# Low-rank products by half columns in alternating banks, the first merge in halves, and half of the second table built behind the first two rows

### What does this kernel compute?

```python
B, S, D, F = 32, 128, 128, 512; R = 16; E = 8; ALPHA = 2.0
h = x @ wi.T + ALPHA * (x @ common_wi_a.T) @ common_wi_b.T
h += ALPHA * (x @ experts_wi_a[e].T) @ experts_wi_b[e].T      # e = expert of the row
h = relu(h)
o = h @ wo.T + ALPHA * (h @ common_wo_a.T) @ common_wo_b.T
o += ALPHA * (h @ experts_wo_a[e].T) @ experts_wo_b[e].T
out = x + o
```

### What does the change do?

The up corrections are multiplied by halves of 256 columns: the first halves of both rounds share the banks of the ups (and wi's), the second halves share the four others. Round 1's half product waits until round 0's half has been copied out of the same banks. Each half is copied by itself, two by ScalarE and two by VectorE. Their factors arrive in two transfers for each round, and the second down factors are issued after wi and the first two rows' x. The first round of down corrections runs chunk by chunk over four experts ahead of up 0, the second round behind up 1. Row 0's merged weights are made in halves, and up 0 begins after the first. ScalarE's four later copies of down corrections come behind relus 2, 4, 6 and 8 and no longer 1, 3, 5 and 7. Some waits that others imply are dropped, and the warm-up is 2944 columns long, which was 3328.

```diff
@@ -10,19 +10,21 @@
 SLOTS = 3
 OUT_BUFS = 4
 OUT_PAIRS = B // 2
-WARM_UP = (512,) * 6 + (256,)
+WARM_UP = (512,) * 5 + (384,)
 FIRST = 2
 EARLY = 16
+SLOT_SEEN = 13
 LOADED_AHEAD = 4
 PE_LOADED_AHEAD, PE_LOADED_FIRST = 12, 2
-COPY_BEHIND = (1, 3, 5, 7)
+ROUND_1_BEHIND = 1
+COPY_BEHIND = (2, 4, 6, 8)
 FROM_PSUM = 3
 HALF = F // 2
 FIRST_COPIES, LAST_COPY = (0, 3, 1), 2
 COPIES_BEFORE_UP = (1, 3, 4)
 
 
-def build(nc, xt_0, xt_1, xt_2, x_0, x_1, ids, wi_t, up_factors, down_factors, wo_t, out):
+def build(nc, xt_0, xt_1, xt_2, x_0, x_1, ids, wi_t, up_first, up_second, down_factors, wo_t, out):
     F32, I32 = mybir.dt.float32, mybir.dt.int32
     ALU, ACT = mybir.AluOpType, mybir.ActivationFunctionType
 
@@ -60,14 +62,15 @@
         wi_ps = bank("wi_ps")
 
         ids_in, wi_in, wo_in = sem("ids_in"), sem("wi_in"), sem("wo_in")
-        upf_in = [sem(f"upf_in{r}") for r in range(ROUNDS)]
+        upf_in = [[sem(f"upf_in{r}_{h}") for h in range(2)] for r in range(ROUNDS)]
         downf_in = [sem(f"downf_in{r}") for r in range(ROUNDS)]
         xt_in = [sem(f"xt_in{k}") for k in range(3)]
         x_in = [sem(f"x_in{k}") for k in range(2)]
 
-        w1_product, w2_product = sem("w1_product"), [sem(f"w2_product{e}") for e in range(E)]
+        w1_product, w2_product = sem("w1_product"), [sem(f"w2_product{r}") for r in range(ROUNDS)]
         up_product, down_product = sem("up_product"), sem("down_product")
-        w1_by_act, w1_by_dve = sem("w1_by_act"), sem("w1_by_dve")
+        w1_copied = [[sem(f"w1_copied{r}_{h}") for h in range(2)] for r in range(ROUNDS)]
         row_w1_made, hidden_made = sem("row_w1_made"), sem("hidden_made")
         w2_copied, w2_merged = sem("w2_copied"), sem("w2_merged")
         wi_copied = sem("wi_copied")
@@ -76,6 +79,16 @@
 
 
 
+        def half_bank(r, h, i):
+            return (up_ps + [wi_ps], low_ps)[h][i][:, r * HALF:(r + 1) * HALF]
+        def halves_made(r, h, i):
+            return (r * 2 + h) * TILES + i + 1
         def table_bank(e):
             return (up_ps + [wi_ps] + low_ps)[e]
 
@@ -84,11 +97,12 @@
         @block.sync
         def _(sp):
             for r in range(ROUNDS):
-                sp.dma_start(upf_sb[:, r, :], up_factors[r, :, :]).then_inc(upf_in[r], 16)
-            for r in range(ROUNDS):
-                sp.dma_start(downf_sb[:, r, :], down_factors[r, :, :]).then_inc(downf_in[r], 16)
+                sp.dma_start(upf_sb[:, r, 0:D + HALF], up_first[r, :, :]).then_inc(upf_in[r][0], 16)
+                sp.dma_start(upf_sb[:, r, D + HALF:D + F], up_second[r, :, :]).then_inc(upf_in[r][1], 16)
+            sp.dma_start(downf_sb[:, 0, :], down_factors[0, :, :]).then_inc(downf_in[0], 16)
             sp.dma_start(wi_sb[:, :], wi_t).then_inc(wi_in, 16)
             sp.dma_start(xt_sb[:, 0:FIRST, :], xt_0).then_inc(xt_in[0], 16)
+            sp.dma_start(downf_sb[:, 1, :], down_factors[1, :, :]).then_inc(downf_in[1], 16)
             sp.dma_start(wo_sb[:, :, :], wo_t).then_inc(wo_in, 16)
             sp.dma_start(xt_sb[:, FIRST:EARLY, :], xt_1).then_inc(xt_in[1], 16)
             sp.dma_start(xt_sb[:, EARLY:B, :], xt_2).then_inc(xt_in[2], 16)
@@ -110,7 +124,7 @@
 
 
             pool.wait_ge(wo_in, 16)
-            pool.wait_ge(row_w1_made, FROM_PSUM)
+            pool.wait_ge(row_w1_made, FROM_PSUM + 1)
             for n, e in enumerate((*FIRST_COPIES, LAST_COPY, *range(TILES, E))):
                 pool.wait_ge(w2_copied, n + 1)
                 pool.tensor_tensor(w2[:, e, :, :].rearrange("p c d -> p (c d)"), w2_raw[:, e, :],
@@ -120,15 +134,15 @@
         def _(act):
             act.dma_start(ids_sb[:, :], ids).then_inc(ids_in, 16)
 
-            for e in (0, 2, 4, 6):
-                act.wait_ge(w1_product, e + 1)
-                act.activation(w1[:, e, :], table_bank(e)[:, :], ACT.Copy).then_inc(w1_by_act, 1)
-            act.wait_ge(w1_by_dve, 3)
-            act.activation(w1[:, 7, HALF:F], table_bank(7)[:, HALF:F], ACT.Copy).then_inc(w1_by_act, 1)
+            for r in range(ROUNDS):
+                for h in range(2):
+                    for i in (0, 2):
+                        act.wait_ge(w1_product, halves_made(r, h, i))
+                        act.activation(w1[:, r * TILES + i, h * HALF:(h + 1) * HALF], half_bank(r, h, i),
+                                       ACT.Copy).then_inc(w1_copied[r][h], 1)
 
             def copy_w2(e):
-                act.wait_ge(w2_product[e], 1)
+                act.wait_ge(w2_product[e // TILES], e % TILES + 1)
                 act.activation(w2_raw[:, e, :], table_bank(e)[:, :], ACT.Copy, scale=ALPHA).then_inc(w2_copied, 1)
 
             def relu(j):
@@ -153,18 +167,21 @@
             def load_expert(j):
                 return dve.value_load(ids_sb[0:1, j:j + 1], min_val=0, max_val=E - 1)
 
-            def copy_w1(e, columns=F):
-                dve.wait_ge(w1_product, e + 1)
-                dve.tensor_copy(w1[:, e, 0:columns], table_bank(e)[:, 0:columns]).then_inc(w1_by_dve, 1)
             def make_row_w1(j):
                 if j == FROM_PSUM:
                     dve.wait_ge(wi_copied, 1)
-                if j >= SLOTS:
+                if j >= SLOT_SEEN:
+                    dve.wait_ge(hidden_made, j - SLOTS + 1)
+                elif j >= SLOTS:
                     dve.wait_ge(up_product, j - SLOTS + 1)
-                dve.scalar_tensor_tensor(
-                    out=row_w1[:, j % SLOTS, :], in0=w1[:, bass.ds(experts[j], 1), :].rearrange("p e f -> p (e f)"),
-                    scalar=ALPHA, in1=wi_sb[:, :] if j < FROM_PSUM else wi_ps[:, :], op0=ALU.mult, op1=ALU.add).then_inc(row_w1_made, 1)
+                for cols in (slice(0, HALF), slice(HALF, F)) if j == 0 else (slice(0, F),):
+                    dve.scalar_tensor_tensor(
+                        out=row_w1[:, j % SLOTS, cols],
+                        in0=w1[:, bass.ds(experts[j], 1), cols].rearrange("p e f -> p (e f)"), scalar=ALPHA,
+                        in1=wi_sb[:, cols] if j < FROM_PSUM else wi_ps[:, :], op0=ALU.mult, op1=ALU.add)\
+                        .then_inc(row_w1_made, 1)
                 if j + LOADED_AHEAD < B:
                     experts.append(load_expert(j + LOADED_AHEAD))
 
@@ -178,13 +195,14 @@
 
             dve.wait_ge(ids_in, 16)
             experts = [load_expert(j) for j in range(LOADED_AHEAD)]
-            copy_w1(1)
-            copy_w1(3)
-            copy_w1(7, HALF)
-            copy_w1(5)
+            for r in range(ROUNDS):
+                for h in range(2):
+                    for i in (1, 3):
+                        dve.wait_ge(w1_product, halves_made(r, h, i))
+                        dve.tensor_copy(w1[:, r * TILES + i, h * HALF:(h + 1) * HALF], half_bank(r, h, i))\
+                            .then_inc(w1_copied[r][h], 1)
             dve.wait_ge(wi_in, 16)
-            dve.wait_ge(w1_by_dve, 4)
-            dve.wait_ge(w1_by_act, 5)
+            dve.wait_ge(w1_copied[1][1], TILES)
             for j in range(EARLY + SLOTS):
                 make_row_w1(j)
 
@@ -219,36 +237,50 @@
             experts = [load_expert(j) for j in range(PE_LOADED_FIRST)]
 
             for r in range(ROUNDS):
-                pe.wait_ge(upf_in[r], 16)
-                for i in range(TILES):
-                    tile = slice(i * TILE_ROWS, (i + 1) * TILE_ROWS)
-                    pe.matmul(table_bank(r * TILES + i)[:, :], upf_sb[tile, r, 0:D], upf_sb[tile, r, D:D + F],
-                              start=True, stop=True).then_inc(w1_product, 1)
-            def w2_products(*experts_and_chunks):
-                for e, c in experts_and_chunks:
-                    r, i = divmod(e, TILES)
-                    tile = slice(i * TILE_ROWS, (i + 1) * TILE_ROWS)
-                    product = pe.matmul(table_bank(e)[:, c * D:(c + 1) * D], downf_sb[tile, r, c * 128:(c + 1) * 128],
-                                        downf_sb[tile, r, F:F + D], start=True, stop=True)
-                    if c == CH - 1:
-                        product.then_inc(w2_product[e], 1)
+                for h in range(2):
+                    pe.wait_ge(upf_in[r][h], 16)
+                    if r == 1:
+                        pe.wait_ge(w1_copied[0][h], TILES)
+                    for i in range(TILES):
+                        tile = slice(i * TILE_ROWS, (i + 1) * TILE_ROWS)
+                        pe.matmul(half_bank(r, h, i), upf_sb[tile, r, 0:D],
+                                  upf_sb[tile, r, D + h * HALF:D + (h + 1) * HALF], start=True, stop=True)\
+                            .then_inc(w1_product, 1)
+            def w2_products(r):
+                pe.wait_ge(downf_in[r], 16)
+                pe.wait_ge(w1_copied[1][r], TILES)
+                for c in range(CH):
+                    for i in range(TILES):
+                        tile = slice(i * TILE_ROWS, (i + 1) * TILE_ROWS)
+                        product = pe.matmul(table_bank(r * TILES + i)[:, c * D:(c + 1) * D],
```

(52 more changed lines are left out.)

### What did one profiled run look like?

How to read it: one execution, slowest core, us unless ns; L and a number is a source line. 1 busy time by engine, 2 the same in 40 slices (tenths; PEclk the granted TensorE clock), 3 DMA queues, 4 the chain that set the end, 5 groups by cost and what they waited for, 6 DMA issues and landing times.

```text
span 69.3 us, 1784 instructions
## 1 busy us (share of the span) xinstructions
PE 66.2 (95%) x599; PEld 62.0 (89%) x599; DVE 30.0 (43%) x53; ACT 26.7 (39%) x47; POOL 10.1 (15%) x12
## 2 busy tenths in 40 slices
PE   5999999999999999999999999999999999999960
PEld 2243999999999999999999999999999999999950
DVE  0006898776877735054053252351450450520230
ACT  2406998888866650230330330320311302303300
POOL 1000007999990000000000000000000000000000
PEclk9999999999999999999999999999999999999999
DMA  0999999999100000220220201202202202202111
GB/s 0 284 304 341 428 434 421 430 425 383 43 0 0 0 9 0 76 76 0 82 74 5 76 24 52 80 5 76 76 0 76 80 5 76 77 4 76 56 57 38
DMA packets 4041, 8.23 MB, mean 119 GB/s; under 512 B 450, under 2 KB 2754, under 8 KB 3650
## 3 DMA queue, kind: packets, MB, share of 16 engines
q1 hardware_dynamic: 4032, 8.13, 31.5%
q10 hardware_dynamic: 2, 0.00, 0.0%
HBM read 6.03 MB, written 2.10 MB: 117 GB/s over the span
## 4 chain that ended last, share of the span: by engine, by line
PE 95%; DVE 0%; issue 0%
PE up_ps L245 41%; PE low_ps L253 40%; PE low_ps L213 4%; PE up_ps L225 3%; PE low_ps L233 2%; PE up_ps L233 2%; PE up_ps L253 2%; PE low_ps L225 1%; DVE out_sb L203 0%; PE wi_ps L233 0%; PE wi_ps L225 0%
## 5 line engine op out<-in xcount | busy, mean ns | idle before, releaser
L136 ACT ACTIVATE hidden<-up_ps 128x512 f32<-128x512 f32 x32 | 19.2, 599 | 34.4 <-PE up_ps L245 34.4
L245 PE MATMUL up_ps<-xt_sb,row_w 128*128 128x128 f32 x256 | 31.3, 275 | 0.0
L253 PE MATMUL low_ps<-w,hidden 128*128 x248 | 30.3, 275 | 0.0
L245 PEld LDWEIGHTS up_ps<-xt_sb,row_w 128*128 128x128 f32 x256 | 29.9, 192 | 0.1
L253 PEld LDWEIGHTS low_ps<-w,hidden 128*128 128x128 f32 x248 | 29.0, 192 | 0.0
L165 DVE SCALAR_TENSOR_TENSOR row_w<-w,wi_ps 128x512 f32<-128x512 f32 x29 | 19.8, 683 | 3.2 <-PE up_ps L245 2.9
L175 DVE TENSOR_TENSOR out_sb<-low_ps,x_sb 128x256 f32<-128x256 f32 x15 | 6.4, 425 | 25.8 <-PE low_ps L253 25.8
L116 POOL TENSOR_TENSOR w<-w_raw,wo_sb 128x512 f32<-128x512 f32 x8 | 9.9, 1284 | 10.3 <-ACT w_raw L132 10.3
L213 PE MATMUL low_ps<-const-bfloat16-1.0 128*128 128x512 bf16 (+1 forms) x7 | 2.9, 594 | 0.8 <-PEq L335 0.8
L158 DVE COPY w<-up_ps 128x512 f32<-128x512 f32 x1 | 0.7, 692 | 5.9 <-PE wi_ps L225 5.9
L213 PEld LDWEIGHTS low_ps<-const-bfloat16-1.0 128*128 128x128 bf16 x7 | 0.9, 135 | 2.1 <-issue 2.1
(11 more groups left out here) (20 smaller groups left out, 13.5 us busy)
## 6 DMA issues: line engine op xcount, KB each, us to landing
x_sb<-x SPq DMA_DIRECT2D x2, 1024.0 KB, 12.6
out<-out_sb SPq DMA_DIRECT2D x15, 128.0 KB, 1.7
xt_sb<-xt SPq DMA_DIRECT2D x1, 1024.0 KB, 8.9
xt_sb<-xt SPq DMA_DIRECT2D x1, 896.0 KB, 6.9
upf_sb<-up_factors SPq DMA_DIRECT2D x2, 320.0 KB, 3.1
downf_sb<-down_factors SPq DMA_DIRECT2D x2, 320.0 KB, 4.7
wi_sb<-wi_t SPq DMA_DIRECT2D x1, 256.0 KB, 5.2
wo_sb<-wo_t SPq DMA_DIRECT2D x1, 256.0 KB, 5.2
```

What stands on the lines that cost most here:

```text
L136: act.activation(hidden[:, j, :, :].rearrange("p c t -> p (c t)"), up_ps[j % SLOTS][:, :], ACT.Relu).then_inc(hidden_made, 1)
L245: product = pe.matmul(up_ps[j % SLOTS][:, c * S:(c + 1) * S], row_w1[:, j % SLOTS, c * 128:(c + 1) * 128], xt_sb[:, j, :], start=True, sto ...
L253: product = pe.matmul(into, hidden[:, j, c, :], w2[:, bass.ds(experts[j], 1), c, :].rearrange("p e d -> p (e d)"), start=(c == 0), stop=(c ...
```

### What were the times without the change?

| what | value |
|---|---|
| time, median of 3 runs (lowest, highest) | 71.77 us (71.17, 71.94) |
| profiled execution, its own time | 71.29 us |
| its span | 69.3 us |
| TensorE matmul busy | 66.2 us (95%) |
| VectorE, ScalarE, GpSimd busy | 30.0, 26.7, 10.1 us |
| chain that ended last, share of TensorE | 95% |
| granted TensorE clock | full in all slices |
| first up starts | 9.44 us |
| DMA, 0 to 25 us | 6.07 MB, 243 GB/s |

### Did it help?

Run time went up by 2.4%.

| | before | the change |
|---|---|---|
| time, median (lowest to highest) of 6 runs | 71.63 us (70.81 to 72.29) | 73.56 us (72.61 to 74.15) |
| ratio to before, 95% interval | | 1.0243 (1.0191 to 1.0296) |
| profiled execution, its own time | 71.29 us | 72.73 us |
| span | 69.3 us | 70.6 us |

Three of the six runs of the change took 1.3 us or more above its fastest (73.93 to 74.15); the ratio leaves them out, so it stands for about 1.7 us, and the median of all six is 1.9 us up.

The account below looks back on a forecast made before the run. TensorE was taken to bound the kernel from the first up; the gain ahead of up 0 is paid back behind up 1, +0.1 less 0.1 to 0.2 for dropped waits, giving 71.6 us, range 70.8 to 72.5.

Parts of the forecast that it names:

- where the time is decided: Start of the third up (up 2): TensorE never idles from the first up on and later work stays the same.
- the price of the moved products: Behind up 1: the 16 moved down products cost TensorE 0.9 to 1.0 us, so up 2 starts near 11.35.
- The 0.22 us for four experts' products: Ahead of up 0: four groups of down products at about 0.22 us each give expert 0's product at 7.85.
- up 0 at 8.5 us, 0.9 us sooner: First up: expert 0's product at 7.85 plus a 0.63 us copy starts it near 8.5, where it was 9.44.
- the first down product at about 6.7 us: Ahead of up 0: banks free near 6.7 us and down factors not much sooner, so its start stays near 6.7.
- what TensorE waited for until 6.70: Before the first down product, in the kernel before: the wait until 6.70 us was taken to be for the down factors.
- six copies without a gap: Half copies on each copying engine, 0.35 to 0.4 us each from near 4.5 us, free the first banks near 6.7.
- the strongest way to the slow side: Later down factors and the half-product chain start the first down product at 7.5 us: 72.5 us; slower by over 1%, 0.21.
- the two first ups: Up 0 and up 1: 0.9 us each; up 1 waits for the third copy until 9.5 and ends at 10.4.

### Why was the prediction wrong?

**The verdict.** About no change was forecast (71.6 us, 70.8 to 72.5), and the kernel became 2.4% slower, 73.56 us against 71.63, outside the range.

**The main cause: work moved out of idle time onto the busy engine.** The down products are made in two rounds of four experts, and the change moved the second round from ahead of up 0 to behind up 1. Ahead of up 0 TensorE has to wait in any case: in the changed kernel for ScalarE to copy expert 0's product out of its bank (it ended at 8.99 us, up 0 began at 9.13), in the kernel before for VectorE to make row 0's merged weights (ended at 9.15). It can do other products in that time; behind up 1 it has nothing else to wait for, and each product delays all later rows. With this move alone, the kernel before took 72.47 us against 71.03, ratio 1.0178 (1.0095 to 1.0262): TensorE idled 1.20 us ahead of up 0, up 0 did not start sooner, and up 2 started at 12.66 us where it was 11.33. In that trace TensorE came to its full pace 0.7 us later than before, to which some 0.35 us of this probably belong. The other way round, putting the second round back ahead of up 0 in the changed kernel (with transfers and warm-up as they were) took it from 72.95 to 71.97 us, ratios to the kernel before of 1.019 and 1.0071.

**Right: where the time is decided, and roughly the price of the moved products.** The prediction held that nearly all hangs on the start of up 2 and that the later stage stays as it is; it runs at 1.79 us for a pair of downs against 1.78. The moved products were to cost 0.9 to 1.0 us behind up 1. They took 0.98 us of weight loads, up 2 followed 1.10 us after the first of them where it had no wait for x, and up 2 itself took 0.11 us more than other ups. The 0.22 us for four experts' products does not come out of the row that was named for it (26 entries in 1.13 us are 0.35 for such a group of eight), but it is what the changed kernel measures (7.42 to 7.64 us).

**The step that failed: up 0 at 8.5 us, 0.9 us sooner, which was to pay for them.** Up 0 came at 9.13, 0.31 us sooner. The prediction had the first down product at about 6.7 us, as before; it started at 7.20. It took the down factors for what TensorE waited for until 6.70 in the kernel before, but those had landed at 6.07, and the wait ended with a copy out of the banks. In the changed kernel two things came at the same time. The factors, issued 0.94 us later, landed at 7.09. And the chain of halved products and copies ended at 7.08: VectorE's first copy began at 4.68 and not 4.5, its six copies took 2.17 us, and between the rounds it idled 0.23 us, since round 1's first products began at 5.58, after round 0's copies out of the same banks (5.44). The sum had six copies without a gap, which gave 6.7. The chain alone is enough: with the old transfers the factors landed at 6.27, the copies ended at 7.48 and the first down product started at 7.62. The prediction had named this as the strongest way to the slow side, with the first down product at 7.5 us and 72.5 us in all, but put only 0.21 on slower. The remaining 0.13 us of the 0.63 by which up 0 came later than forecast lie between that product and up 0.

**A term mis-sized: the two first ups.** They took 2.04 us from the start of up 0 to that of the moved products, where 1.8 and a wait of 0.1 were counted. The same two took 1.89 us in the kernel before and 1.95 in it with only the order changed. The other 0.09 stand at up 1, which began 0.14 us after the third copy out of the banks had ended (9.97 us).

**A term that was missing: x for rows 2 to 15.** Its transfer stands behind two more issues and ended TensorE's wait at 12.44 us, 0.28 us late; up 2 followed 1.27 us after the first moved product instead of 1.10. This is what the chain of waits names, and it isn't the cause: with the transfers as they were, the kernel took 72.95 us, as it did with the new ones, and up 2 started at 12.67 us with no wait for a transfer. Against the kernel before, the traces give -0.31 (up 0), +0.15 (two ups against 1.89) and +1.27 (moved products and the wait), +1.11 us at up 2; with 0.11 in up 2 and 0.06 at the first pair of downs it is 1.28 of the 1.3 us in the span.

**What stays open.** The median of all six runs is 1.9 us up where the ratio stands for 1.7, since half of them took 1.3 to 1.5 us more than the fastest. No trace of the changed kernel shows such a run. A sister kernel, with only the transfers put back, had one of 74.21 us beside four of 72.57 to 72.92, and its trace has TensorE at half pace until 9.65 us; that this is what lengthens the long runs of the change is likely, but only argued. Such runs are more frequent with the shorter warm-up in the forms of the changed kernel (7 of 15 against 2 of 18), yet one with the longer warm-up was at half pace until 10.0 us; what decides it wasn't found. And with the second round put back ahead of up 0, the changed kernel was still 0.7% slower than before (71.97 us, ratio 1.0071). Its spans, 69.3 to 70.1 us in nine of ten runs, are nearly those of before (69.1 to 69.8), so most of the 0.5 us lies outside the traced work, where no trace shows it. Halving the products and copies gained nothing.

### What carries over to other kernels?

Work that fills a wait is free where it stands and costs its full time where the engine is busy. Before moving some off the path to the first row, ask what the row will wait for next: here it was a copy or a merge by another engine, which ended no sooner for it, so TensorE idled and then paid. A wait that ends at the same moment as a landing need not be for the landing: look when the transfer landed, and what else the engine waits for. Before reading an order as worth nothing from two medians, compare the pace of like instructions in both traces, since a half pace of a few microseconds hid a gain of 1.4 us.

### What did the runs show of the hardware?

- TensorE's pace doubles once in the first 10 us, at a time that differs by kernel and run. The four tiles' down products stood 0.21 us apart until 9.65 us in one trace (with the transfers put back) and 0.11 us apart from 7.42 us on in the changed kernel's. Both levels fit a clock of 1.2 and 2.4 GHz. A clock row that is full in all slices, as in the kernel before, does not show that the clock was full from the start: the traces' records of the clock begin with its full level, at 5.91 us in the kernel before, 3.89 in the changed one, 9.26 and 10.00 in its forms with the second round put back ahead of up 0, and the pace doubles there. What lies ahead of the record is shown as full. In the one of 10.00 us TensorE went from its warm-up (ended at 3.70 us) to its first product (3.71) without a gap. The Trainium skill, "TensorE: Matmul & The Clock Gate", Part 1, says that the array's clock has these two levels, that it is released by the engine's activity, and that the moment of the change varies from run to run; the traces agree on the levels and on the variation. The Trainium skill, in the same Part 1, also warns that the trace's clock events have been seen to be unreliable; here two traces of ten have none, and in the others they agree with the pace.
- One late change of pace is worth about 1.3 us here: with the transfers put back the span was 72.1 us where the pace doubled at 9.65 us, and 70.9 with the longer warm-up where it had doubled by 6.3. The same kernel with the shorter warm-up took 74.21 us in the first of these executions and 72.57 to 72.92 in four others. Shortening the warm-up by 384 columns in the kernel before changed nothing (ratio 1.0014, 0.9959 to 1.0069), and restoring it did not keep every run short (74.15 us in one of four).
- Going from products of full width to those of 32 rows, or back, costs about 0.2 us here. In the kernel before with only the order changed, the starts behind up 1 are 11.35, 11.56 and 11.77 us as the moved round begins and 12.44, 12.66 and 12.87 as it ends, 0.21 us apart instead of 0.11.
- The same bytes in smaller pieces moved slower at first. With the up factors in rows of 1.5 and 1 KB (4329 packets in all) three kernels had 125 to 169 GB/s between 3 and 4 us; with rows of 2.5 KB (4041 packets) seven had 382 to 410. The rows of the changed kernel and of the kernel before for that stretch:

```profile
3.00:4.00 1.00, 0.93 (x10) 0.53 (x12) 0.00 (x0) 0.00 (x0) 0.00 (x0) 1.00 0.72 125
...
3.00:4.00 1.00, 0.96 (x7) 0.27 (x9) 0.00 (x0) 0.00 (x0) 0.00 (x0) 1.00 1.07 392
```

They have the time in TensorE's matmuls and weight loads, VectorE, ScalarE and GpSimd with counts, then the granted clock, the DMA share and GB/s.
